# One decoder layer: the last norm's sums, two orders on ScalarE, and a stacked bias product with filling products

## What was changed

Five things are changed.

1. In the first head pair, ScalarE empties the first query bank of the next pair after three of the four groups of exponentials, not after all four.
2. The down-bias product: VectorE writes each tile's scores three times side by side (24 to 72 columns with the tiles between them), the transposes give 72 rows (STACK) that hold scores in rows 0 to 7, 32 to 39 and 64 to 71, the bias stands in the same rows of one array (three loads, cleared first), and high and low parts are put into these groups, so that one product of 72 rows replaces three of 8 rows.
3. `keep_busy` adds products of 128 rows x 512 columns on weights already loaded, whose result nobody reads: 3 before tile 3's bias product, 2 after each of tiles 3 to 6, 8 more before the first gather, 5 after it.
4. In the last expert, ScalarE scales the first piece of the expert before (`y_evac(e - 1, 0)`) ahead of the last rounding of the hidden rows (`h_high`).
5. The last norm: VectorE's add of tiles 1 to 4 also gives the row sum, so ScalarE's pass for the sum is gone, and ScalarE squares tiles 1, 2, 3, 4 (before: sums and squares of 1, 3, 5); VectorE takes statistics of tiles 0, 5, 6 (before: 0, 2, 4, 6), and normalises 5 and 6 (before: 6). Orders of the tiles and of the stores follow.

```diff
+    STACK = 72
-        FIN = (0, 2, 1, 4, 3, 5, 6)
-        FIN_ACT = (1, 3, 5)
+        FIN = (0, 1, 2, 5, 3, 4, 6)
+        FIN_ACT = (1, 2, 3, 4)
+        FIN_OUT = (0, 1, 2, 3, 5, 4, 6)
...
             def turn_scores(i):
-                pe.wait_ge(m["score_ok"], HALVES[i][1])
+                pe.wait_ge(m["stack_ok"], HALVES[i][1])
...
-                products(o[:, :], lambda a, k: scoreT[a][0:NE, n * P:(n + 1) * P], lambda b, k: dn_b[b][0:NE, :], 1)\
+                nc.tensor.matmul(o[:, :], scoreT[0:STACK, n * P:(n + 1) * P], dn_b[0:STACK, :], start=True, stop=True)\
                     .then_inc(ready("db", n)[0], 1)
...
             turn_scores(1)
+            pe.wait_ge(free[3], LAST[3])
+            pe.wait_ge(m["gu_hi"], 1)
+
+            def keep_busy(count):
+                for _ in range(count):
+                    nc.tensor.matmul(banks[3][:, :], w_gu[0][:, 0, 0, 0:P], w_gu[0][:, 0, 0, 0:D], start=True, stop=True)
+
+            keep_busy(3)
             for n in range(3, NT):
                 down_bias(n)
+                keep_busy(2)
+            keep_busy(8)
...
             for k in range(3):
                 gather(0, k)
+            keep_busy(5)
...
             for p in range(NP_ - 1):
-                exps(p)
-                if p >= 1:
+                if p:
+                    exps(p)
                     wo_high(p)
+                else:
+                    exps(0, range(3))
+                    qk_evac(1, 0)
+                    exps(0, range(3, 4))
...
+                if not more:
+                    y_evac(e - 1, 0)
                 h_high(e, KC - 1, hT[e % 2])
                 if e:
-                    y_evac(e - 1, 0)
                     if more:
+                        y_evac(e - 1, 0)
...
             def last_sums(n):
                 i = FIN_ACT.index(n)
                 act.wait_ge(m["c_add"], n + 1)
-                nc.scalar.activation(unused[:, 0], acc[:, n, :], ACT.Copy, accum_out=fsum[:, i:i + 1])\
-                    .then_inc(m["fsum_ok"], 1)
-                act.wait_ge(m["fsum_ok"], i + 1)
-                nc.scalar.activation(unused[:, 1], acc[:, n, :], ACT.Square, bias=fsum[:, i:i + 1], scale=-float(D),
+                if i >= 2:
+                    act.wait_ge(m["fsq_ok"], i - 1)
+                nc.scalar.activation(unused[:, n % 2], acc[:, n, :], ACT.Square, bias=fsum[:, i:i + 1], scale=-float(D),
                                      accum_out=fsq[:, i:i + 1]).then_inc(m["fsq_ok"], 1)
...
+            def stack_scores(n):
+                nc.vector.tensor_scalar(score3[:, n // 4].rearrange("p (g j e) -> p g j e", g=3, j=4)[:, :, n % 4, :],
+                                        sc2[:, n % 2, :].unsqueeze(1).to_broadcast([P, 3, NE]), 0.5, None, ALU.mult)\
+                    .then_inc(m["stack_ok"], 1)
...
+                if n in FIN_ACT:
+                    i = FIN_ACT.index(n)
+                    nc.vector.scalar_tensor_tensor(acc[:, n, :], banks[SUM_BANK[n]][:, :], 1.0, acc[:, n, :], ALU.mult,
+                                                   ALU.add, accum_out=fsum[:, i:i + 1]).then_inc(m["c_add"], 1)
```

More of the change, by code:

```diff
@@ L62, in decoder_layer @@
         half = sb("half", [P, NT])
+        score3 = sb("score3", [P, 2, 3 * 4 * NE])
         tick = sb("tick", [P, 1])
@@ L98, in decoder_layer @@
         more_id = sb("more_id", [P, 3])
-        fsum = sb("fsum", [P, 3])
-        fsq = sb("fsq", [P, 3])
+        fsum = sb("fsum", [P, 4])
+        fsq = sb("fsq", [P, 4])
         fbias = sb("fbias", [P, NT])
@@ L198, in decoder_layer @@
         raw_dnb = f("raw_dnb", 38128, D)
-        dn_b = [one("dnb_hi", 42352, D), one("dnb_lo", 38128, D)]
-        scoreT = [one(f"scoreT{i}", 19968 + i * T, T) for i in range(2)]
+        dn_b = one("dn_b", 42352, D)
+        scoreT = one("scoreT", 19968, T)
         GU_AT, DN_AT = (10752, 38768), (26112, 19968)
@@ L254, in decoder_layer @@
             gu_hi gu_lo gu_mm gl_ok up_ok sg_ok pr_ok hh_ok h_hi h_lo dn_hi dn_lo dn_mm
-            xg_mm xg_hi xg_lo y_out sel_ok lo7_ok c_mm c_add fsum_ok fsq_ok fb_ok fin_ok dnb_hi dnb_lo st_hi moreb_ok""".split()
+            xg_mm xg_hi xg_lo y_out sel_ok lo7_ok c_mm c_add fsq_ok fb_ok fin_ok dnb_hi dnb_lo st_hi moreb_ok stack_ok""".split()
         m = {n: sem(n) for n in names}
@@ L353, in decoder_layer @@
         SUM_BANK = (0, 1, 2, 3, 5, 6, 7)
-        FIN = (0, 2, 1, 4, 3, 5, 6)
-        FIN_ACT = (1, 3, 5)
-        FIN_DONE = (0, 2, 1, 4, 3, 5)
+        FIN = (0, 1, 2, 5, 3, 4, 6)
+        FIN_ACT = (1, 2, 3, 4)
+        FIN_DONE = (0, 1, 2, 3, 4)
+        FIN_OUT = (0, 1, 2, 3, 5, 4, 6)
         def turn_of(n):
@@ L435, in _ @@
             sp.dma_start(raw_g, t["w_x3"][1]).then_inc(in_wg, 16)
-            sp.dma_start(raw_dnb[0:NE, :], t["dn_b"]).then_inc(in_dnb, 16)
+            sp.wait_ge(m["ones_col"], 2)
+            for g in range(3):
+                sp.dma_start(raw_dnb[32 * g:32 * g + NE, :], t["dn_b"]).then_inc(in_dnb, 16)
             for b in range(3, NB):
@@ L502, in _ @@
             o = out.rearrange("b s d -> (b s) d").rearrange("(n p) d -> p n d", p=P)
-            for n in FIN:
-                if n + 1 < NT:
+            for n in FIN_OUT:
+                if n in FIN_DONE:
                     sp.wait_ge(m["fin_ok"], FIN_DONE.index(n) + 1)
                 else:
-                    sp.wait_ge(m["ln_ok"], NT + 1)
+                    sp.wait_ge(m["ln_ok"], NT + n - 4)
                 sp.dma_start(o[:, n, :], acc[:, n, :]).then_inc(out_done, 16)
@@ L877, in turn_scores @@
                     j = n - HALVES[i][0]
-                    mm = nc.tensor.transpose(o[0:NE, j * P:(j + 1) * P], row[:, n, D:D + NE], ident[:, :])
+                    mm = nc.tensor.transpose(o[0:STACK, j * P:(j + 1) * P], score3[:, i, j * NE:j * NE + STACK],
+                                             ident[:, :])
                 mm.then_inc(ready("st", i)[0], 1)
@@ L1185, in qk_evac, with exps @@
                 done_.then_inc(m["qk_out"], 1)
-            def exps(p):
-                for g in range(4):
+            def exps(p, groups=range(4)):
+                for g in groups:
                     act.wait_ge(m["neg_max_ok"], 4 * p + g + 1)
@@ L1263, in scores_high @@
                 act.wait_ge(*ready("st", i))
-                nc.scalar.copy(scoreT[0][0:NE, n0 * P:n1 * P], bank("st", i)[0:NE, 0:(n1 - n0) * P])\
+                nc.scalar.copy(scoreT[0:STACK, n0 * P:n1 * P], bank("st", i)[0:STACK, 0:(n1 - n0) * P])\
                     .then_inc(m["st_hi"], 1)
@@ L1285, in _ @@
             for p in range(NP_ - 1):
-                exps(p)
-                if p >= 1:
+                if p:
+                    exps(p)
                     wo_high(p)
+                else:
+                    exps(0, range(3))
+                    qk_evac(1, 0)
+                    exps(0, range(3, 4))
                 for j in range(8):
-                    qk_evac(p + 1, j)
+                    if p or j:
+                        qk_evac(p + 1, j)
                     if j in (1, 3, 5) and p + 2 < NP_:
@@ L1328, in _ @@
                 gate_tanh(j)
-            act.wait_ge(in_dnb, 16)
-            split_hi(dn_b[0][0:NE, :], raw_dnb[0:NE, :]).then_inc(m["dnb_hi"], 1)
+            act.wait_ge(in_dnb, 16 * 3)
+            split_hi(dn_b[0:STACK, :], raw_dnb[0:STACK, :]).then_inc(m["dnb_hi"], 1)
             for b, chunks in enumerate(CHUNKS):
@@ L1476, in _ @@
             last_norm(0)
+            last_sums(2)
             last_sums(3)
-            last_norm(2)
             last_norm(1)
[L1480 to L1483, removed]
+            last_sums(4)
+            for n in (2, 3, 4):
+                last_norm(n)
         @block.vector
@@ L1754, in assign @@
                 nc.vector.tensor_copy(slot_u[:, n, :], slot_f[:, s, :]).then_inc(m["slot_ok"], 1)
+                if n < 5:
+                    stack_scores(n)
             def bias_add(n):
@@ L1764, in scores_low @@
                 dve.wait_ge(m["st_hi"], i + 1)
-                split_lo(scoreT[1][0:NE, n0 * P:n1 * P], bank("st", i)[0:NE, 0:(n1 - n0) * P],
-                         scoreT[0][0:NE, n0 * P:n1 * P]).then_inc(done("st", i)[0], 1)
+                split_lo(scoreT[STACK - NE:STACK, n0 * P:n1 * P], bank("st", i)[STACK - NE:STACK, 0:(n1 - n0) * P],
+                         scoreT[STACK - NE:STACK, n0 * P:n1 * P]).then_inc(done("st", i)[0], 1)
             def gu_low(c, s, k):
@@ L1804, in _ @@
                 .then_inc(m["gub_ok"], 1)
+            nc.vector.memset(score3[:, :, :], 0.0)
             nc.vector.memset(csum[:, 0, :], 0.0).then_inc(m["csum_ok"], 1)
@@ L1830, in _ @@
             wo_low(p)
+            dve.wait_ge(m["wo_lo"], NP_)
+            nc.vector.memset(raw_dnb, 0.0).then_inc(m["ones_col"], 1)
             divide(p)
@@ L1896, in _ @@
             dve.wait_ge(m["dnb_hi"], 1)
-            split_lo(dn_b[1][0:NE, :], raw_dnb[0:NE, :], dn_b[0][0:NE, :]).then_inc(m["dnb_lo"], 1)
```

(27 more changed lines are left out.)

## What the kernel has to compute

```python
x = _layernorm(x + attn(x))            # 16 heads of 128, causal, softmax
x = _layernorm(x + xattn(x, ctx))      # linear attention over 375 context rows, gated
h = x.reshape(-1, 512)
top_vals, top_idx = top_k(h @ router_weight.T + router_bias, 2)
scores = zeros(T, 8).at[rows, top_idx].set(softmax(top_vals))
gate, up = split(einsum('th,ehj->etj', h, gate_up_proj) + gate_up_proj_bias)
act = (clip(up, -7, 7) + 1) * min(gate, 7) * sigmoid(1.702 * min(gate, 7))
expert_out = einsum('eti,eih->eth', act, down_proj) + down_proj_bias[:, None, :]
x = _layernorm(x + einsum('te,eth->th', scores, expert_out))
```

## The kernel as it stood

| | before |
|---|---|
| time, median of 3 (us) | 841.42 |
| profiled execution: time / span (us) | 842.99 / 841.2 |
| mean granted TensorE clock | 0.983 |
| TensorE busy | 823.8 us, 98% |
| VectorE / ScalarE / GpSimd busy | 483.2 / 319.1 / 110.4 us |
| chain that ended last: TensorE / ScalarE / DMA / VectorE | 92% / 2% / 2% / 2% |

### One profiled run, no edit

How to read it: one execution, slowest core, us unless ns; L and a number is a source line. 1 busy time by engine, 2 the same in 40 slices (tenths; PEclk the granted TensorE clock), 3 DMA queues, 4 the chain that set the end, 5 groups by cost and what they waited for, 6 DMA issues and landing times.

```text
span 841.2 us, 12659 instructions
## 1 busy us (share of the span) xinstructions
PE 823.8 (98%) x4899; PEld 729.6 (87%) x4899; DVE 483.2 (57%) x924; ACT 319.1 (38%) x718; POOL 110.4 (13%) x98
## 2 busy tenths in 40 slices
PE   9999999999999999999999999999998999999994
PEld 7989898989999898988899888888876988888883
DVE  4536445363645455384861234544678787788765
ACT  4443324242433324352343222122144265555434
POOL 0000000000000000000100000101122245555541
PEclk9999999999999999999999999999995999999998
DMA  9990643615030003003110011110077666676335
GB/s 317 352 324 7 207 137 135 207 44 165 7 101 7 25 5 128 1 6 137 51 38 0 1 37 38 63 37 27 26 262 228 244 199 199 209 192 180 72 56 179
DMA packets 36382, 97.80 MB, mean 116 GB/s; under 512 B 7096, under 2 KB 9656, under 8 KB 33632
## 3 DMA queue, kind: packets, MB, share of 16 engines
q1 hardware_dynamic: 32560, 88.70, 31.5%
q0 software_dynamic: 3760, 8.26, 4.6%
HBM read 64.11 MB, written 31.92 MB: 114 GB/s over the span
## 4 chain that ended last, share of the span: by engine, by line
PE 92%; ACT 2%; DMA 2%; DVE 2%; issue 1%; POOL 0%; POOLq 0%; SPq 0%; ACTq 0%; DVEq 0%
PE bank L321 71%; PE bank L732 3%; PE bank L636 3%; PE bank L766 3%; PE bank L659 2%; PE bank L827 2%; PE bank L718 1%; PE bank L1067 1%; PE bank L1025 1%; PE bank L804 1%; PE bank L853 1%; ACT prob L1194 1%; DMA y_acc<-y,meta 1%; DMA acc<-y_acc 1%; PE bank L891 1%
## 5 line engine op out<-in xcount | busy, mean ns | idle before, releaser
L321 PE MATMUL bank<-w_kv,cT 128*125 128x512 f32 x576 | 143.5, 400 | 0.0
L321 PE MATMUL bank<-xT,w_qkv 128*128 128x512 f32 (+1 forms) x672 | 137.8, 365 | 0.7 <-ACT qT L1184 0.7
L321 PEld LDWEIGHTS bank<-xT,w_qkv 128*128 128x128 f32 x672 | 122.1, 188 | 15.8 <-ACT qT L1184 1.1
L321 PEld LDWEIGHTS bank<-w_kv,cT 128*125 128x125 f32 x576 | 104.2, 186 | 23.7
L321 PE MATMUL bank<-x_g,w_gu 128*128 128x288 f32 x768 | 109.3, 300 | 1.1 <-DVE x_g L1488 1.1
L321 PEld LDWEIGHTS bank<-x_g,w_gu 128*128 128x128 f32 x768 | 105.4, 191 | 2.4 <-issue 1.7
L522 POOL TENSOR_TENSOR ln_rs<-ln_ve,half 128x1 f32<-128x1 f32 (+2 forms) x16 | 11.2, 704 | 619.2 <-DVE ln_ve L1617 604.9
L321 PE MATMUL bank<-w_o,zT 128*128 128x512 f32 x336 | 78.7, 392 | 0.0
L321 PE MATMUL bank<-w_qkv,xT 128*128 128x256 f32 x588 | 77.3, 287 | 0.0
L321 PEld LDWEIGHTS bank<-w_o,zT 128*128 128x128 f32 x336 | 62.4, 188 | 12.7
L321 PEld LDWEIGHTS bank<-w_qkv,xT 128*128 128x128 f32 x588 | 72.2, 191 | 0.0
(11 more groups left out here) (180 smaller groups left out, 1237.1 us busy)
## 6 DMA issues: line engine op xcount, KB each, us to landing
x_rows<-blank SPq DMA_DIRECT2D x9, 2084.0 KB, 15.6
raw_gu<-in_w_gu_dram SPq DMA_DIRECT2D x8, 2048.0 KB, 8.0
raw_w<-in_w_qkv_dram SPq DMA_DIRECT2D x22, 512.0 KB, 8.9
raw_dn<-in_w_down_dram SPq DMA_DIRECT2D x8, 1024.0 KB, 5.3
raw_c<-in_ctx_t_dram SPq DMA_DIRECT2D x8, 750.0 KB, 4.3
raw_o<-in_w_o_dram SPq DMA_DIRECT2D x8, 512.0 KB, 4.4
xg<-x_rows SPq DMA_DIRECT2D x7, 512.0 KB, 6.3
raw_kv<-in_w_kv_dram SPq DMA_DIRECT2D x2, 1024.0 KB, 6.8
```

The source lines that it names most:

```text
L321: last = nc.tensor.matmul(mm_out, lhs(a, k), rhs(b, k), start=(k == 0 and i == 0), stop=(k == n - 1 and i == 2))
```

## On the chip

The edit saved 0.51% of the run time.

The changed kernel takes 836.95 us (median of 5 runs, 836.87 to 837.37) where the kernel before took 841.43 us in the same comparison (5 runs, 841.34 to 842.78). The ratio is 0.9949, with a 95% interval of 0.9938 to 0.996: 4.5 us are gained. The profiled execution of the changed kernel took 836.93 us, with a span of 835.1 us and a mean granted clock of 0.991.

What follows compares the result with a forecast made beforehand. TensorE was taken to set the time up to about 822 us, with a tail of adds, norms and stores behind it; 841.4 - 0.7 - 1.6 - 2.5 = 836.6 us, range 834.3 to 839.6.

Steps and rivals of the forecast that it cites:

- First pair: First head pair: TensorE's 0.75 us wait for the emptied query bank goes, as it is emptied before the last exponentials: minus 0.7.
- Bias stretch: Down-bias products to first gate/up part: fillers bring the clock back earlier, that part gains up to 2.3: minus 1.6 us net.
- the 642 to 644 forecast: Bias stretch: with fillers starting near 637 us, the granted clock is expected back near 642 to 644 us.
- Tail: Last expert and last norm: earlier scaling and less ScalarE and VectorE norm work, together minus 2.5 us.
- ends near 835 instead of 837.8: Last norm:, VectorE's order ends near 835 us instead of 837.8; with the earlier scaling included, minus 2.5 us.
- the 0.9 foreseen: Last expert: scaling done about 1.2 us earlier moves the three scatters and the reload of the sums by 0.9 or so.
- The other side: Bias stretch: clock stays at 0.50 under fillers, first gather and gate/up start over 3 us later: 842.3 us; slower given 0.03.
- the second term of this sum: Bias stretch: the net gain of 1.6 us from the clock coming back before the first gate/up part.

## Looking back

### Why the prediction held, and what of it was mis-sized

The kernel was predicted at 836.6 us (834.3 to 839.6) as a sum of three gains, 0.7, 1.6 and 2.5 us; it takes 836.95. The total is right, the terms are each off by a part, and the parts make up for each other, which is luck.

The cause of the 4.5 us is not one thing. By stages of the profiles, with one part undone at a time: emptying the first query bank before the last exponentials gives 1.07 us (33.76 against 32.69 us), the fillers together with the stacked product 1.25 us (746.62 without the fillers against a mean of 745.37), the last norm 1.14 us (32.61 against 31.47). These make 3.5. The rest, about 1.0 by subtraction, is not shown by a stage; it goes with the earlier scaling in the last expert, which gives a late reload of the sums more slack, and with the start-up, which alone varies by 0.95 us. The medians say the same in another way: the kernel is slower by 1.3 us with the old order of the first pair, by 1.5 without the fillers, and by 2.0 with both parts of the tail (the norm and the scaling) put back, 4.8 in all.

**First pair, predicted 0.7, measured 1.1.** The step was that TensorE no longer waits 0.75 us for the query bank when this is emptied before the last exponentials. The mechanism was right: with the old order alone put back the kernel took 838.24 us, and the wait of 0.81 us was there again. The wait on the row was a lower bound; the stage lost 1.07 us.

**Bias stretch, predicted 1.6, measured 1.2.** The step was that the fillers bring the clock back before the products of the first expert's gate/up part, at 0.2 us for VectorE's copies and up to half a microsecond of delay for the gather's first transposes. That part gained 2.04 us (5.47 to 3.43), as said. It was foreseen that fewer bias products bring nothing by themselves: without the fillers the middle took 746.62 us, against 746.65 before. The clock came back before 640 us, earlier than the 642 to 644 forecast, and the fillers did not hold the transposes back: these start about 3.1 us after the gather is issued in both kernels. Two sizes were off. From the router's products near 616 us to the first transposes of the gather the changed kernel needs 28.23 us (615.02 to 643.25) where the one before needed 27.34 (616.85 to 644.19), so the way there cost 0.9 and not 0.2. To the issue of the first gather it is 24.28 us in the kernel before, 24.84 with the stacked product alone, 24.47 with the fillers alone and 25.14 with both: about 0.6 us go with VectorE's copies of the scores for the stack, the rest with the fillers. And part of the gain is given back afterwards, which the prediction did not have: TensorE now comes too early for VectorE. The chain of the changed kernel, still in expert 0:

```profile
657.16 1.22 DVE w_dn L1510
658.38 0.43 DVE gl L2035
658.80 0.43 DVE up L2039
...
660.57 0.29 DVE x_g L1510
...
661.11 6.62 PE bank L323 x48
```

VectorE splits down weights (1.22 us) ahead of the clamps and of the gathered rows for which TensorE then waits. By the timelines TensorE is 3.70 us ahead of the kernel before at the second gate/up part (649.79 against 653.49) and 2.97 ahead at expert 6's down product (803.63 against 806.60): 0.73 us went into this wait. The account closes: 0.85 us lost from the start of the middle to the gather's transposes, 0.72 gained from its transposes to the gate/up part, 2.04 in that part, 0.73 lost in the wait, which leaves the 1.18 between 746.65 and 745.47.

**Tail, predicted 2.5, measured 1.1 by the stage for the norm, 2.0 by the medians for norm and scaling.** The step that was mis-sized is the base of the subtraction, that VectorE's order of the last norm "ends near 835 instead of 837.8". The first number was good: from TensorE's last bank (819.21 + 8.18 = 827.39) to the end of the last normalisation (831.48 + 0.55 = 832.03) it is 4.6 us, as worked out (835 less 830.4). The second was one execution with a late reload: 7.4 us from bank to end, where the same code of the tail, put back into the changed kernel, took 5.5 (827.23 to 832.70). The profiled execution before took 842.99 us against a median of 841.42, which was in the table; a part of its tail was not the kernel's usual one. The prediction also says of ScalarE only that it gets no norm more; in fact VectorE takes over a norm from it (0.54 us, tile 5).

The scatters did move by the 0.9 foreseen: the third starts 9.98 us after expert 6's first down product instead of 10.95. But in an execution with a punctual reload this is worth 0.2 us or less (31.6 against 31.5 us for the tail), as the adds then wait for TensorE's banks. Its use shows in the median and in the spread: with the scaling alone put back the kernel took 838.76 us instead of 836.95. With the early scaling the ranges are 0.5 us (changed kernel, 5 runs), 0.5 (old order of the first pair, 4), 1.0 (old norm, 5; no fillers, 5) and 1.45 (fillers kept with three products of 8 rows, 4); with the late scaling 2.9 (scaling alone put back, 6 runs) and 2.6 (norm and scaling put back, 10), and in the kernel before 1.4 (5 runs), 2.9 (11) and 3.1 (13). More runs give wider ranges too, so this is a hint and no measure. That the wide ranges come from the reload is shown in one execution only, the profiled one before; the long runs of the other kernels have no trace.

**The other side.** The way to a slower kernel that was named, a clock that stays at 0.50 under the fillers so that they hold the first gather, did not come about here, but it is real: with the fillers kept and the stack undone the kernel took 845.99 us, since the gather's transposes started at 652.15 instead of 643.25. The stacked product is worth nothing alone and 9.0 us where the fillers are there.

### What to carry to other kernels

Fillers on an in-order engine are paid for until the clock is back: ten of them took 4.63 us at the low clock and 2.31 at the high one. Put them where the engine would wait anyway, count how long they run at the low clock, and clear that place of other small products first. Before a stage is subtracted from a profile, compare the profiled execution's own time with the median: an excess of 1.6 us was as large as the second term of this sum. An order that gives a DMA more slack may leave the fastest run as it is and still lower the median: 836.54 and 836.87 us were the fastest runs with the late and the early scaling, 838.76 and 836.95 us the medians.

### What the runs showed of the hardware

In the kernel with fillers and three products of 8 rows per tile, the profile shows TensorE busy for all of every window from 636 to 652 us, and the granted clock stayed at 0.50 (1.2 GHz); with one product of 72 rows in place of the three, and the same fillers, it rose between 639 and 640 us. In both the fillers were products of 128 rows and 512 columns. Two things differ ahead of the rise, and no run takes them apart: the rows of the bias products, and the pauses of about 0.6 us in each round of 2.72 us that only the first of the two kernels has. In the kernel before, products of 8 rows alone followed each other, three every 1.28 us, and the clock was 0.50 there too (three rows of the timeline, and one window with the clock behind the busy times):

```profile
638.78 0.62 PE L321 MATMUL bank<-dnb_lo,scoreT 8*128 8x512 f32 x1
...
640.06 0.62 PE L321 MATMUL bank<-dnb_lo,scoreT 8*128 8x512 f32 x1
...
641.34 0.62 PE L321 MATMUL bank<-dnb_lo,scoreT 8*128 8x512 f32 x1
...
640.00:642.00 2.00, 2.00 (x6) 1.53 (x5) 2.00 (x3) 1.60 (x2) 0.00 (x0) 0.50 0.13 52
```

The thin product costs as much time as the wide one: in the changed kernel's chain, still at the low clock, one bias product of 72 rows takes 0.43 us and two fillers of 128 rows 0.85, and a product of 8 rows in the rows above a third of 1.28, 0.43 again. The Trainium skill, "TensorE: Matmul & The Clock Gate", section "Why this matters for your kernels", says the same of a product of 32 rows against one of 128. Its section "Wait — 56ns, not 53.3ns?" gives 426.7 ns for 512 columns at the low clock and 215.7 ns at the high one; the trace agrees with 0.43 us at the low clock, and shows 231 ns, 7% more, at the high one (2.31 us for ten fillers).

VectorE's add that also gives the row sum costs hardly more than the plain one: 685 ns against 684 on 128 x 512, and 0.08 us for reading the sum, where ScalarE's pass for the sum was 619 ns and 186 ns for the reading.
